# Second attention of a two-layer block: TensorE turns the rounded exponentials in place of the DMA queue

## The chip, the cores and the metric

One core of a Trainium2 chip runs the whole kernel in one launch. The metric is the device time of that launch in microseconds, the median of three runs. The engines are TensorE (PE, its weight loads are listed as PEld), VectorE (DVE), ScalarE (ACT), GpSimd (POOL) and SyncE (SP), which here only issues DMAs.

## The reference, cut to what matters

The input is x (8 batches of 100 tokens, 512 wide) with a context of 8 x 361 rows. Four stages follow each other: layer 0 attention (16 heads of 128, rope), layer 0 feed-forward with ternary weights, layer 1 attention, and a layer 1 mixture of experts. Only layer 1's attention is touched. It looks at the keys of all batches together:

```python
# h = layernorm(x) as 800 tokens; ctx as 8*361 = 2888 keys; 16 heads of 32
q = h @ Wq + bq;  k, v = split(ctx @ Wkv + bkv)
q = fake_quant_sym(q, per token and head)      # round(q / step) * step
k = fake_quant_sym(k, per key and head)
v = fake_quant_sym(v, per channel)             # one step for each of the 512 columns
p = softmax(q @ k.T * 32 ** -0.5)              # 800 x 2888 for each head
p = fake_quant_unsigned(p, per row)            # round(p / (max(p) / 255)) * step
out = x + gate * ((p @ v) @ Wp + bp)
```

The largest entry of a row of exponentials is scaled to 255, so the rounded exponentials are the integers 0 to 255. The exact row sum divides the product with v at the end.

## The kernel before, in words

Each stage is a function with its own block of five engine programs, and a block ends for all engines together. `layer1_context` projects the context in 23 chunks of 128 keys (`NK`; the last has 72) into K3T (keys on the free axis, for the scores) and Vf (keys on partitions), and gathers the maximum of |v| in `vmax` (L944). `layer1_attention` is the stage of the change.

Its unit of work `u` is one tile of 128 tokens and one head: 6 tiles of 16 heads, and a last tile of 32 tokens whose 16 heads are packed by four into 4 units, 100 units in all. The 2888 keys of a unit fall into three pieces of 1024, 1024 and 840 (`PIECE`). For each unit and piece:

- TensorE computes the scores twice: once for the row maximum (`scores_max`, L1143) and, when the maximum of all three pieces is known, again for the exponentials (`scores_exp`, the same line). Both go to the three two-bank PSUM tiles `pS`. Maxima use them in the order 0, 2, 1 and exponentials in the order 1, 0, 2, so each fill of a tile waits for the reader of the fill before: `scores_max` for an exponential, `scores_exp` for a maximum.
- VectorE reduces the maximum (`maximum`, L1386), and after the third piece `bias` works out the exponent's bias (L1393, L1398).
- ScalarE takes the exponential and rounds it to int16 in `E` (`exps`, L1336), with the sum of the unrounded values.
- GpSimd casts the integers to bf16 in `I` (L1283).
- SP issues two DMA transposes a unit, of 16 and of 7 chunks (L1075, L1077), into one of three buffers of `IT`, keys on partitions.
- TensorE multiplies the 23 chunks of `IT` with v (`values`, L1186), three units later (`LAG` = 3), into `pV`, where 16 heads lie side by side. `finish` (L1404 to L1416) divides them by the row sums.

Every engine runs its list in the order written. At step u TensorE issues, for s = 0, 1, 2: `scores_max(u + 1, s)`, `scores_exp(u, s)`, and then behind piece 0 `values(u - 3)`, and behind pieces 1 and 2 one half each of `extra(u)`. VectorE issues `maximum(u + 1, 0)`, 1 and 2 and then `bias(u + 1)`.

`extra(u)` is the small work between tiles, given to fixed heads i of a tile: the next tile's normalised rows are turned ("x", i = 0), projected to q ("q0" to "q2", i = 2, 4, 5) and the rounded q turned ("q3a", "q3b", i = 12, 15); the tile before is turned ("o", i = 3) and projected out ("y0" to "y2", i = 6, 7, 8). All of them go through the one bank `pX` in the order of the list `USES`: TensorE waits in `take` until the use before is copied out, which ScalarE does for all but the y parts, and VectorE for these. Six extras of a tile are matmuls of two halves; the other four are turns and have work in the second half only.

Ahead of the first unit, v is scaled to integers. GpSimd reduces `vmax` over partitions (L1238), VectorE works out the steps (L748, L750), then v is multiplied by the inverse steps, 7 of the 11 pairs of chunks by VectorE (L1454) and the last 4 (`AIDED`) by GpSimd (L1261), and rounded by VectorE (L1456, L1472). The first tile's q goes through the same engines in between. Last, VectorE takes the first maximum.

Of the kernel before, what the change touches and what calls it, by code (L numbers as in the profile page):

```python
# [778 lines left out]
def layer1_context(nc, env, ctxF, bkv, Wq, bq, Wp, bp):  # L779
# [3 lines left out]
    K3T, Vf, vmax = env["K3T"], env["Vf"], env["vmax"]  # L783
    with ExitStack() as ctx:
# [14 lines left out]
        k3 = sb("k3", [128, 2, H1, 3 * D1], BF16)  # L799
        stats, std, eps = sb("stats", [128, 6]), sb("std", [128, NT, 1]), sb("eps", [128, 1])  # L800
# [14 lines left out]
        next_in = sem("next_in")  # L815
# [85 lines left out]
        def _(dve):  # L901
# [17 lines left out]
            for k in range(NK + 1):  # L919
# [28 lines left out]
                dve.drain()  # L948


def layer1_attention(nc, env):
# [6 lines left out]
    K3T, V, vstep, Vf, vmax = (env[k] for k in ("K3T", "V", "vstep", "Vf", "vmax"))  # L958
# [4 lines left out]
    CUT = 16  # L963
# [8 lines left out]
    LAG, NIT = 3, 3  # L972
    with ExitStack() as ctx:
# [9 lines left out]
        vall, vinv = sb("vall", [128, D]), sb("vinv", [128, D])  # L983
# [25 lines left out]
        IT = part(NIT * NK * 64).bitcast(BF16).rearrange("p (b c q) -> p b c q", b=NIT, c=NK)  # L1009
        On, OT = part(D), part(D).rearrange("p (c q) -> p c q", c=KC)  # L1010
# [6 lines left out]
        pV, pX = ps("pV", [128, 512]), ps("pX", [128, 512])  # L1017

        pack_in, vall_ready, vstep_ready, v_scaled = sem("pack_in"), sem("vall_s"), sem("vstep_s"), sem("v_scaled")
# [43 lines left out]
        AIDED = PAIRS[7:]  # L1063

        @block.sync
        def _(sp):
            sp.wait_ge(zero_ready, 1)
            for k in range(NE + OVER):
                sp.dma_start(env["xslot"][128 * k:128 * (k + 1), :], zero[:]).then_inc(env["slots_zero"], 16)
            for u in range(NU):  # L1070
                b = u % NIT
                if u >= NIT:
                    sp.wait_ge(v_full, u - NIT + 1)
                sp.wait_ge(rounded, PARTS * u + 2)
                sp.dma_start_transpose(IT[:, b, 0:CUT, :], I[:, u % 2, 0:128 * CUT]).then_inc(it_in[b], 16)  # L1075
                sp.wait_ge(rounded, PARTS * u + 3)
                sp.dma_start_transpose(IT[:, b, CUT:NK, :], I[:, u % 2, 128 * CUT:128 * NK]).then_inc(it_in[b], 16)  # L1077
                if u == H1 * LAST - 5:

                    sp.wait_ge(qnew_ready, NT)  # L1080
                    for j in range(PACK):
                        sp.dma_start(qpack[R6 * j:R6 * (j + 1), :], qstep[0:R6, LAST % 2, PACK * j:PACK * (j + 1)])\
                            .then_inc(pack_in, 16)

        @block.tensor
        def _(pe):
            def take(use):
                if PLACE[use]:
                    pe.wait_ge(x_free, PLACE[use])

            def turn_x(t):
# [3 lines left out]
                for c in range(KC):  # L1095
                    mm = nc.tensor.transpose(pX[:, c * r:(c + 1) * r], xn[0:r, c * 128:(c + 1) * 128], ident[0:r, 0:r])
                mm.then_inc(x_full, 1)

            def project(part, lhs, w, r, chunks):
                a, b = COLS[part]  # L1100
                for c in chunks:
                    mm = nc.tensor.matmul(pX[0:r, 0:b - a], lhs[:, c, 0:r], w[:, c, a:b], start=(c == 0), stop=(c == KC - 1))
# [3 lines left out]
            def project_q(t, part, chunks=range(KC)):  # L1106
# [3 lines left out]
                project(part, xnT, wq, rows(t), chunks)  # L1110

            def project_O(t, part, chunks=range(KC)):
# [4 lines left out]
                project(part, OT, wp, rows(t), chunks)  # L1117

            def turn_q(t, j):
# [3 lines left out]
                out = pX[:].bitcast(BF16)  # L1123
# [6 lines left out]
            def turn_O(t):  # L1130
                take(("o", t))
                pe.wait_ge(O_ready, t + 1)
                for c in range(KC if t < LAST else 1):
                    mm = nc.tensor.transpose(pX[:, c * 128:(c + 1) * 128], On[:, c * 128:(c + 1) * 128], ident[:])
# [38 lines left out]

            def values(u):
                t, i, packed = spot(u)
                pe.wait_ge(it_in[u % NIT], 32 * (u // NIT + 1))
                if i == 0 and t:
                    pe.wait_ge(O_ready, t)
                for ch in range(NK):
                    n = KROWS[ch]  # L1180
                    if packed:
                        out = pV[:, 128 * i:128 * (i + 1)].rearrange("q (j d) -> q j d", d=D1)
                        rhs = V[0:n, ch, :].rearrange("k (j p d) -> k j p d", j=PACK, p=PACK)[:, :, i, :]
                    else:
                        out, rhs = pV[:, i * D1:(i + 1) * D1], V[0:n, ch, i * D1:(i + 1) * D1]
                    mm = nc.tensor.matmul(out, IT[0:n, u % NIT, ch, :], rhs, start=(ch == 0), stop=(ch == NK - 1))  # L1186
                mm.then_inc(v_full, 1)
# [26 lines left out]
            for c in range(KC):  # L1214
                mm = nc.tensor.transpose(pX[:, c * 128:(c + 1) * 128], vstep[:, c * 128:(c + 1) * 128], ident[:])
# [5 lines left out]
            for u in range(NU + LAG):  # L1221
                for s in range(PARTS):
# [14 lines left out]
        def _(pool):  # L1237
            nc.gpsimd.partition_all_reduce(vall[:], vmax[:], 128, bass.bass_isa.ReduceOp.max).then_inc(vall_ready, 1)  # L1238
# [20 lines left out]
            def scale_values(a):  # L1259
                v = Vf[:, a:a + 2, :]  # L1260
                nc.gpsimd.tensor_tensor(v, v, vinv[:].unsqueeze(1).to_broadcast([128, 2, D]), ALU.mult).then_inc(v_scaled, 1)  # L1261

            pool.wait_ge(vstep_ready, 1)
            for a in AIDED[0:2]:
                scale_values(a)
            add_bias_q(0)
            scale_values(AIDED[2])
            scale_q(0)
            scale_values(AIDED[3])
# [5 lines left out]
            for u in range(NU):  # L1275
                t, i, packed = spot(u)
                for s in range(PARTS):
                    key, keys = PIECE[s]
                    if s == 0 and u >= 2:

                        pool.wait_ge(it_in[(u - 2) % NIT], 32 * ((u - 2) // NIT + 1))
# [12 lines left out]
        def _(act):  # L1294
            def copy_extra(use):
# [4 lines left out]
                act.wait_ge(x_full, PLACE[use] + 1)  # L1300
                if name == "vT":
                    nc.scalar.copy(vT[:], pX[:].rearrange("p (c n) -> p c n", c=KC)[:, :, 0]).then_inc(x_free, 1)
                elif name in ("q0", "q1", "q2"):
                    a, b = COLS[int(name[1])]
                    nc.scalar.copy(qb[0:r, a:b], pX[0:r, 0:b - a]).then_inc(x_free, 1)
# [3 lines left out]
                elif name == "x":  # L1309
                    nc.scalar.copy(xnT[:, :, 0:r], pX[:, 0:KC * r].rearrange("p (c t) -> p c t", c=KC)).then_inc(x_free, 1)  # L1310
                    act.drain()
                    act.sem_inc(xnT_ready, 1)
                elif name == "o":

                    nc.scalar.copy(OT[:, :, 0:r], pX[:, 0:KC * r].rearrange("p (c t) -> p c t", c=KC)).then_inc(x_free, 1)
                    act.drain()
                    act.sem_inc(OT_ready, 1)
                else:
                    j, n = (0 if name == "q3a" else 1), (8 if t < LAST else H1)
                    nc.scalar.copy((Q3T if t < LAST else Q3P)[:, 8 * j:8 * j + n, :],  # L1320
                                   pX[:].bitcast(BF16)[0:96, 0:n * r].rearrange("p (r t) -> p r t", t=r)).then_inc(x_free, 1)
                    act.drain()
                    act.sem_inc(q_ready, 1)

# [15 lines left out]
            for name in ("x", "q0", "q1", "q2", "vT", "q3a", "q3b"):  # L1340
                copy_extra((name, 0))
            for u in range(NU + LAG):
                for s in range(PARTS):
                    if u < NU:
                        exps(u, s)
                    if s == 0 and u:
                        copy_extra(extra(u - 1))
            copy_extra(("o", LAST))

        @block.vector  # L1350
        def _(dve):
# [49 lines left out]
            def finish(t):  # L1401
# [604 lines left out]
```

## Time and profile before

| | |
|---|---|
| median of 3 runs | 1861.94 us (1859.92 to 1864.19) |
| profiled execution, own time | 1865.13 us |
| its span | 1863.4 us |
| mean granted TensorE clock | 0.936 of full speed |
| busy share of the span | PE 87%, PEld 49%, DVE 59%, ACT 46%, POOL 20% |
| layer 1 attention, first instruction to the next stage's | 1056.9 to 1610.0 us |

The page cuts the span into 40 slices of 46.6 us; the touched stage is slices 23 to 34. A busy PE is modelled and can overlap itself in the counts. A stretch of TensorE is given with its granted clock: 1.00 is 2.4 GHz, 0.50 is 1.2 GHz, and a number between the two is a mean over both.

### The profile page before, as it was taken

Reading aid. Unit: us, or ns where it says so; the run is one execution under the profiler, and the core shown is the slowest. Engines: PE = TensorE matmul, PEld = TensorE weight load, DVE = VectorE, ACT = ScalarE, POOL = GpSimd, SP = SyncE. Lnnn points to the kernel's source line nnn. Section 1 sums busy time; section 2 is a strip of 40 time slices with the busy share of each in tenths; the row PEclk is TensorE's granted clock in tenths of the full one; section 3 lists DMA queues with packets and bytes.
Section 4 is the critical chain, followed back from the end, with each engine's and each line's share of the span. In section 5 each row is a group of like instructions: output and inputs, shape, how many; then the busy total and the mean of one; then the engine's idle time right before and its main releaser. Section 6 shows DMA issues by size and latency. Waiting matters only on the chain. (4 is left out here: it accounts for less than half of the span.)

```text
span 1863.4 us, 26124 instructions
## 1 busy us (share of the span) xinstructions
PE 1623.6 (87%) x9011; PEld 909.9 (49%) x9011; DVE 1093.8 (59%) x2111; ACT 851.3 (46%) x1542; POOL 379.2 (20%) x399
## 2 busy tenths in 40 slices
PE   4899999999999998588999648888888898789993
PEld 1555555555555554375555413444344343547772
DVE  4564646455554644444777688888888888231112
ACT  1433343434343434341444337877878777202210
POOL 0000000000000000000000046666666666120103
PEclk9899999999999999799999868999899888799997
DMA  9100000000000000500210149889899888688974
GB/s 302 41 1 20 0 20 0 20 0 20 0 20 3 17 5 0 192 29 23 91 34 26 46 141 162 159 156 163 147 163 163 151 154 149 170 262 288 340 241 128
DMA packets 350957, 188.74 MB, mean 101 GB/s; under 512 B 306242, under 2 KB 312302, under 8 KB 350862
## 3 DMA queue, kind: packets, MB, share of 16 engines
q1 hardware_dynamic: 346574, 173.60, 38.7%
q0 software_dynamic: 4288, 13.90, 2.1%
q8 instruction: 56, 0.92, 0.2%
q14 instruction: 39, 0.32, 0.1%
HBM read 90.86 MB, written 21.23 MB: 60 GB/s over the span
## 5 line engine op out<-in xcount | busy, mean ns | idle before, releaser
L1143 PE MATMUL d_pS<-K3T,d_Q3T 96*128 96x512 bf16 (+1 forms) x1152 | 330.0, 402 | 59.1 <-DVE d_mx L1386 40.3
L1336 ACT ACTIVATE Vf<-d_pS,d_nm,d_qstep 128x1024 int16<-128x1024 f32 (+1 forms) x288 | 331.6, 1152 | 92.6 <-PE d_pS L1143 78.6
L1386 DVE TENSOR_REDUCE d_mx<-d_pS 128x1 f32<-128x1024 f32 (+1 forms) x300 | 343.4, 1156 | 50.6 <-PE d_pS L1143 46.2
L1283 POOL CAST Vf<-Vf 128x1024 bf16<-128x1024 int16 (+1 forms) x300 | 295.2, 992 | 172.3 <-ACT Vf L1336 144.9
L351 ACT ACTIVATE a_P<-a_pS,a_nm,a_qscale 100x461 f32<-100x461 f32 x128 | 94.2, 737 | 228.9 <-DVE a_nm L458 228.8
L1143 PEld LDWEIGHTS d_pS<-K3T,d_Q3T 96*128 96x128 bf16 x1152 | 87.6, 102 | 226.0 <-DVE d_mx L1386 131.6
L836 POOL MEMSET identb<- 128x128 bf16 x1 | 0.2, 204 | 862.5 <-POOLq L546 862.5
L456 DVE TENSOR_REDUCE a_mx<-a_pS 100x1 f32<-100x461 f32 x128 | 81.2, 634 | 102.6 <-PE a_pS L255 99.2
L223 PE MATMUL a_pR<-a_wq,a_xnT 128*100 128x512 f32 x256 | 120.9, 617 | 7.1 <-DVE a_qr L409 6.3
L254 PE MATMUL a_pS<-a_kT,a_qT 128*100 128x461 f32 x256 | 120.8, 553 | 4.6 <-ACT a_kT L347 2.6
L283 PE MATMUL a_pY<-a_wo,a_aT 128*100 128x512 f32 x256 | 115.8, 595 | 5.3 <-DVE a_aT L477 5.3
L1910 DVE COPY e_y<-e_pO 128x512 f32<-128x512 f32 x28 | 19.4, 692 | 147.4 <-PE e_pO L1735 147.4
L273 PE MATMUL a_pV<-a_PTs,a_v 128*128 128x400 f32 (+2 forms) x256 | 93.5, 508 | 12.6 <-ACT a_PTs L362 12.4
L1186 PEld LDWEIGHTS d_pV<-scratch,Vf 128*128 128x128 bf16 (+1 forms) x2300 | 77.1, 98 | 29.2 <-issue 7.0
L868 PE MATMUL c_pK<-scratch 128*128 128x512 f32 (+1 forms) x184 | 83.9, 599 | 3.5 <-POOL identb L838 1.8
L868 PE MATMUL c_pV<-scratch 128*128 128x512 f32 (+1 forms) x184 | 82.7, 592 | 0.0
L211 PE MATMUL a_pR<-a_wkc,a_ctx 128*128 128x512 f32 (+1 forms) x288 | 73.9, 407 | 9.3 <-DVE a_wkc L396 9.3
L1723 PE MATMUL e_pH<-e_xsT,e_w 128*128 128x128 f32 (+1 forms) x672 | 81.1, 278 | 0.0
L1186 PE MATMUL d_pV<-scratch,Vf 128*128 128x32 bf16 (+2 forms) x2300 | 78.3, 181 | 2.0 <-DMA Vf<-Vf 2.0
L1723 PEld LDWEIGHTS e_pH<-e_xsT,e_w 128*128 128x128 f32 (+1 forms) x672 | 78.0, 186 | 0.7 <-issue 0.5
L263 PEld LDWEIGHTS a_pT<-ident,a_P 100*128 100x128 f32 (+2 forms) x512 | 51.1, 147 | 52.9 <-issue 35.7
L1735 PE MATMUL e_pO<-e_w,e_hT 128*128 128x512 f32 x168 | 76.6, 593 | 0.0
(304 smaller groups left out, 2459.6 us busy)
## 6 DMA issues: line engine op xcount, KB each, us to landing
e_w<-in_w SPq DMA_DIRECT2D x28, 704.0 KB, 7.2
e_w<-in_w SPq DMA_DIRECT2D x28, 512.0 KB, 8.0
xslot<-d_zero SPq DMA_DIRECT2D x28, 256.0 KB, 3.1
e_got<-xslot SPq DMA_DIRECT2D x28, 256.0 KB, 5.1
yslot<-e_y POOLq DMA_DIRECT2D x28, 256.0 KB, 6.8
a_kr<-in_ctxT SPq DMA_DIRECT2D x8, 722.0 KB, 4.1
scratch<-in_ctxF SPq DMA_DIRECT2D x11, 512.0 KB, 3.8
e_w<-in_w SPq DMA_DIRECT2D x28, 192.0 KB, 9.3
```

What stands on the lines that cost most here:

```text
L223: mm = nc.tensor.matmul(out[0:n, :], lhs[c], rhs[c], start=(c == 0), stop=(c == KC - 1))
L254: nc.tensor.matmul(pS[h % 2][0:T, 0:KEYS0], qT[:, h, :], kT[:, h // REP, :], start=True, stop=False)
L273: mm = nc.tensor.matmul(pV[:, 0:REP * T], v_sb[0:n, c, g * HD:(g + 1) * HD], PTs[0:n, g % 2, c, :], start=(c == 0), stop=(c == 3))
L283: mm = nc.tensor.matmul(pY[0:T, :], aT[:, h, :], wo_sb[:, h, :], start=(h == 0), stop=(h == HQ - 1))
L351: nc.scalar.activation(P[:, i % 3, :], pS[i % 2][0:T, 0:KEYS0], ACT.Exp, bias=nm[:, i:i + 1], scale=qscale[:, i:i + 1], accum_out=den[:, i ...
L868: mm = nc.tensor.matmul(out[0:n, :], ctx_sb[i][:, d, 128 * c:128 * c + n], wkv[:, d, half * D:(half + 1) * D], start=(d == 0), stop=(d == ...
L1143: mm = nc.tensor.matmul(out[:, a:a + n], Q3T[:, i, :], K3T[:, i, key + a:key + a + n], start=True, stop=True)
L1186: mm = nc.tensor.matmul(out, IT[0:n, u % NIT, ch, :], rhs, start=(ch == 0), stop=(ch == NK - 1))
L1283: nc.gpsimd.tensor_copy(I[:, u % 2, key:key + keys], E[:, u % 2, key:key + keys]).then_inc(rounded, 1)
L1336: nc.scalar.activation(E[:, u % 2, key:key + keys], pE[s][:, 0:keys], ACT.Exp, bias=nm[:, u % 2:u % 2 + 1], scale=qpack[:, i:i + 1] if pac ...
L1386: nc.vector.tensor_reduce(mx[:, first + s:first + s + 1], pM[s][:, 0:PIECE[s][1]], AX, ALU.max)\
L1723: mm = nc.tensor.matmul(pH[k % 2][0:EROWS[m], 128 * m:128 * (m + 1)], w1_sb[b][:, c, m * 128:m * 128 + EROWS[m]], xsT[k % 2][:, c, :], sta ...
```

## The change

The DMA transposes are gone. TensorE turns the 23 chunks of a unit itself (`turn_e`, three parts of 8, 8 and 7 chunks, one unit after the exponentials), each part into one PSUM bank of bf16, and the bank is copied to `IT` as 512 or 448 float32 words: part 0 by ScalarE, parts 1 and 2 by VectorE. `pV` is given up for a second `pX` bank. All turns, values and extras take the two banks in turns, by their place in the longer list `USES`. A unit's product with v now goes to such a bank and ScalarE copies its 32 columns (128 in the packed tile) to a new SBUF tile `O`; `finish` reads `O`. `IT` has two buffers in place of three, and `values` runs two units behind. The halves of an extra move: the first stands at the end of step u, the second behind piece 0 of step u + 1.

Ahead of the units: the reduction of `vmax` over partitions moves into the end of the context stage, and VectorE waits for it there. GpSimd scales no values any more. VectorE scales all of them, and the first six pairs are rounded by ScalarE with two copies (to int16 and from it to bf16). SP's small loads of the packed tile's steps no longer stand behind transposes.

```diff
 # layer1_context
+            pool.wait_ge(vmax_ready, 1)                       # POOL, end of its list
+            nc.gpsimd.partition_all_reduce(vall[:], vmax[:], 128, bass.bass_isa.ReduceOp.max).then_inc(vall_ready, 1)
...
+            dve.sem_inc(vmax_ready, 1)                        # DVE, end of its list
+            dve.wait_ge(vall_ready, 1)
 # layer1_attention
-    CUT = 16
+    CUTS = ((0, 8), (8, 16), (16, NK))
-    LAG, NIT = 3, 3
+    LAG, NIT, NX = 3, 2, 2
...
-        pV, pX = ps("pV", [128, 512]), ps("pX", [128, 512])
+        pX = [ps(f"pX{i}", [128, 512]) for i in range(NX)]
...
-        USES += [extra(u) for u in range(NU + LAG) if extra(u)] + [(n, LAST) for n in ("o", "y0", "y1", "y2")]
+        for u in range(NU + LAG):
+            if 0 <= u - 1 < NU:
+                USES.append(("t0", u - 1))
+            if 0 <= u - 2 < NU:
+                USES.append(("v", u - 2))
+            if 0 <= u - 1 < NU:
+                USES += [("t1", u - 1), ("t2", u - 1)]
+            if extra(u):
+                USES.append(extra(u))
+        USES += [(n, LAST) for n in ("o", "y0", "y1", "y2")]
...
+        def columns(u, s):
+            a, b = CUTS[s]
+            return IT[:, u % NIT, a:b, :].rearrange("p r t -> p (r t)").bitcast(F32), tile((f"t{s}", u))[:, 0:64 * (b - a)]
...
-        AIDED = PAIRS[7:]
+        AIDED = PAIRS[0:6]
...
-                sp.dma_start_transpose(IT[:, b, 0:CUT, :], I[:, u % 2, 0:128 * CUT]).then_inc(it_in[b], 16)
...
-                sp.dma_start_transpose(IT[:, b, CUT:NK, :], I[:, u % 2, 128 * CUT:128 * NK]).then_inc(it_in[b], 16)
...
             def take(use):
-                if PLACE[use]:
-                    pe.wait_ge(x_free, PLACE[use])
+                if PLACE[use] >= NX:
+                    pe.wait_ge(freed(use), PLACE[use] // NX)
...
+            def turn_e(u, s):
+                take((f"t{s}", u))
+                pe.wait_ge(rounded, PARTS * u + s + 1)
+                out = tile((f"t{s}", u))[:].bitcast(BF16)
+                a, b = CUTS[s]
+                for ch in range(a, b):
+                    mm = nc.tensor.transpose(out[:, 128 * (ch - a):128 * (ch - a + 1)], I[:, u % 2, 128 * ch:128 * (ch + 1)],
+                                             identb[:])
+                mm.then_inc(x_full, 1)
+
             def values(u):
                 t, i, packed = spot(u)
-                pe.wait_ge(it_in[u % NIT], 32 * (u // NIT + 1))
-                if i == 0 and t:
-                    pe.wait_ge(O_ready, t)
+                take(("v", u))
+                for s in range(PARTS):
+                    copied(pe, (f"t{s}", u))
...
 # TensorE's loop over u, s
                     if u < NU:
                         scores_exp(u, s)
-                    if s == 0:
-                        if u >= LAG:
-                            values(u - LAG)
-                    else:
-                        extra_work(extra(u), s - 1)
+                    if s == 0 and u:
+                        extra_work(extra(u - 1), 1)
+                    if s == 1 and 0 <= u - 2 < NU:
+                        values(u - 2)
+                    if 0 <= u - 1 < NU:
+                        turn_e(u - 1, s)
+                extra_work(extra(u), 0)
...
 # ScalarE's loop
                     if s == 0 and u:
                         copy_extra(extra(u - 1))
+                    if s == 1 and 0 <= u - 2 < NU:
+                        copy_values(u - 2)
+                    if s in (0,) and 0 <= u - 1 < NU:
+                        copy_columns(u - 1, s)
...
 # VectorE's loop, end of a step
                 if u + 1 < NU:
                     maximum(u + 1, 2)
                     bias(u + 1)
+                if 0 <= u - 1 < NU:
+                    copy_columns(u - 1, 1)
+                if 0 <= u - 1 < NU:
+                    copy_columns(u - 1, 2)
```

## Rows read from the trace of the kernel before

**Rows 1.** Busy us, count, clock and DMA share: before the units, 400 us of them, a fast stretch
```profile
core 0: us, PE busy (x) PEld busy (x) DVE busy (x) ACT busy (x) POOL busy (x), PEclk, DMA share, GB/s
1057.00:1098.00 41.00, 12.13 (x54) 8.35 (x54) 31.83 (x34) 3.67 (x7) 16.86 (x8) 0.60 0.47 180
1150.00:1550.00 400.00, 351.30 (x3232) 172.68 (x3232) 340.50 (x487) 320.36 (x529) 260.27 (x264) 0.92 0.86 155
1408.00:1479.00 71.00, 61.43 (x597) 31.59 (x596) 62.10 (x90) 58.41 (x98) 47.23 (x49) 0.97 0.91 161
```
**Rows 2.** The line L1398, once a unit, from 1150 to 1550 us
```profile
L1398 DVE TENSOR_SCALAR d_nm<-d_top,d_nqstep x82: 212/214/216, 1150.5 to 1545.3; 128x1 f32<-128x1 f32 x82
```
**Rows 3.** Waits from 1150 to 1550 us: who for whom, total us, times, longest
```profile
PEld d_pS L1143 <- DVE d_mx L1386: 105.8, 184, 2.7
PEld d_pS L1143 <- ACT Vf L1336: 46.3, 86, 1.4
DVE d_mx L1386 <- PE d_pS L1143: 40.5, 89, 1.1
POOL Vf L1283 <- DMA Vf<-Vf: 14.7, 10, 2.8
```
**Rows 4.** Groups by line and shape, 1150 to 1550 us: busy us, mean ns
```profile
L1386 DVE TENSOR_REDUCE d_mx<-d_pS 128x1 f32<-128x1024 f32 x164 | 200.4, 1222 | 29.4 <-PE d_pS L1143 26.7
L1336 ACT ACTIVATE Vf<-d_pS,d_nm,d_qstep 128x1024 int16<-128x1024 f32 x164 | 197.5, 1204 | 69.7 <-PE d_pS L1143 59.6 <-POOL Vf L1283 5.4 <-issue 3.4
```
**Rows 5.** Timeline of one unit at full clock: start us, length us, engine, instruction
```profile
1193.21 1.02 DVE L1386 TENSOR_REDUCE d_mx<-d_pS 128x1 f32<-128x840 f32 x1
...
1194.52 0.84 PEld L1186 LDWEIGHTS d_pV<-scratch,Vf 128*128 128x128 bf16 x23
1194.56 0.21 DVE L1398 TENSOR_SCALAR d_nm<-d_top,d_nqstep 128x1 f32<-128x1 f32 x1
...
1194.69 3.42 DVE L1386 TENSOR_REDUCE d_mx<-d_pS 128x1 f32<-128x1024 f32 x3
...
1195.96 0.11 PEld L1143 LDWEIGHTS d_pS<-K3T,d_Q3T 96*128 96x128 bf16 x2 [0.55 <-DVE d_mx L1386]
...
1198.01 0.55 PEld L1143 LDWEIGHTS d_pS<-K3T,d_Q3T 96*128 96x128 bf16 x4
...
1198.43 0.21 DVE L1398 TENSOR_SCALAR d_nm<-d_top,d_nqstep 128x1 f32<-128x1 f32 x1
1198.67 1.23 DVE L1386 TENSOR_REDUCE d_mx<-d_pS 128x1 f32<-128x1024 f32 x1
1198.68 0.84 PEld L1186 LDWEIGHTS d_pV<-scratch,Vf 128*128 128x128 bf16 x23
```
**Rows 6.** Timeline, weight loads of bf16 turns, context stage at full clock
```profile
1037.15 0.91 PEld L852 LDWEIGHTS c_pT<-identb,c_k 128*96 128x96 bf16 x15 [0.31 <-issue]
```
**Rows 7.** Timeline: half of a query projection; two VectorE instructions back to back
```profile
1190.94 0.73 PEld L1102 LDWEIGHTS d_pX<-wq,d_xnT 128*128 128x128 f32 x4
...
1191.64 0.26 PEld L1143 LDWEIGHTS d_pS<-K3T,d_Q3T 96*128 96x128 bf16 x2
...
1214.11 0.41 DVE L1428 SCALAR_TENSOR_TENSOR X<-d_pX,gate,X 128x192 f32<-128x192 f32 x1
1214.43 0.67 DVE L1362 TENSOR_REDUCE d_amax<-d_qb 128x16 f32<-128x512 f32 x1
```
**Rows 8.** Groups of copies out of PSUM, by line, whole trace
```profile
L1910 DVE COPY e_y<-e_pO 128x512 f32<-128x512 f32 x28 | 19.4, 692 | 147.4 <-PE e_pO L1735 147.4
L1310 ACT COPY d_xnT<-d_pX 128x512 f32<-128x512 f32 x6 | 3.5, 576 | 2.1 <-PE d_pX L1096 2.1
L1320 ACT COPY d_Q3T<-d_pX 96x1024 bf16<-96x1024 bf16 x12 | 11.9, 996 | 23.2 <-PE d_pX L1126 23.2
```
**Rows 9.** Timeline between the context stage and the first unit
```profile
1053.03 0.69 DVE L946 TENSOR_TENSOR c_k<-c_rest,c_k 72x512 bf16<-72x512 f32 x1
...
1056.91 0.55 DVE L1356 TENSOR_SCALAR d_xn<-X,mv,rstd 128x512 f32<-128x512 f32 x1 [3.19 <-PEq L784]
...
1062.68 1.80 POOL L1238 PARTITION_ALL_REDUCE d_vall<-vmax  x1 [196.72 <-issue]
...
1098.35 3.29 DVE L1386 TENSOR_REDUCE d_mx<-d_pS 128x1 f32<-128x1024 f32 x3
```
**Rows 10.** Timeline at the stage's end
```profile
1595.43 1.29 PEld L1186 LDWEIGHTS d_pV<-scratch,Vf 128*128 128x128 bf16 x23 [2.27 <-DMA Vf<-Vf]
```
**Rows 11.** DMA issues: count, median us from issue to landing
```profile
Vf<-Vf SPq DMA_TRANSPOSE x200, 4.3
```

More of the change, by code:

```diff
@@ L1054, in layer1_attention, with tile, full, freed @@
         USES = [(n, 0) for n in ("x", "q0", "q1", "q2", "vT", "q3a", "q3b")]
-        USES += [extra(u) for u in range(NU + LAG) if extra(u)] + [(n, LAST) for n in ("o", "y0", "y1", "y2")]
-        PLACE = {use: n for n, use in enumerate(USES)}
+        for u in range(NU + LAG):
[8 more added lines that the diff above has]
+        USES += [(n, LAST) for n in ("o", "y0", "y1", "y2")]
+        PLACE = {use: n for n, use in enumerate(USES)}
+        def tile(use):
+            return pX[PLACE[use] % NX]
+        def full(engine, use):
+            engine.wait_ge(x_full, PLACE[use] + 1)
+        def freed(use):
+            return x_free[PLACE[use] % NX]
+        def copied(engine, use):
+            engine.wait_ge(freed(use), PLACE[use] // NX + 1)
+        def columns(u, s):
+            a, b = CUTS[s]
+            return IT[:, u % NIT, a:b, :].rearrange("p r t -> p (r t)").bitcast(F32), tile((f"t{s}", u))[:, 0:64 * (b - a)]
+        def heads_of(u):
+            t, i, packed = spot(u)
+            n = 128 if packed else D1
+            return O[:, t % 2, i * n:(i + 1) * n], tile(("v", u))[:, 0:n]
         def rows(t):
@@ L1109, in project_q @@
                     pe.wait_ge(xnT_ready, t + 1)
-                project(part, xnT, wq, rows(t), chunks)
+                project(tile((f"q{part}", t)), part, xnT, wq, rows(t), chunks)
             def project_O(t, part, chunks=range(KC)):
@@ L1116, in project_O @@
                     pe.wait_ge(wp_ready, 1)
-                project(part, OT, wp, rows(t), chunks)
+                project(tile((f"y{part}", t)), part, OT, wp, rows(t), chunks)
             def turn_q(t, j):
@@ L1122, in turn_q @@
                 pe.wait_ge(q3_ready, t + 1)
-                out = pX[:].bitcast(BF16)
+                out = tile((("q3a", "q3b")[j], t))[:].bitcast(BF16)
                 for h in range(8 if t < LAST else H1):
@@ L1309, in copy_extra @@
                 elif name == "x":
-                    nc.scalar.copy(xnT[:, :, 0:r], pX[:, 0:KC * r].rearrange("p (c t) -> p c t", c=KC)).then_inc(x_free, 1)
+                    nc.scalar.copy(xnT[:, :, 0:r], out[:, 0:KC * r].rearrange("p (c t) -> p c t", c=KC)).then_inc(freed(use), 1)
                     act.drain()
@@ L1313, in copy_extra @@
                 elif name == "o":
-                    nc.scalar.copy(OT[:, :, 0:r], pX[:, 0:KC * r].rearrange("p (c t) -> p c t", c=KC)).then_inc(x_free, 1)
+                    nc.scalar.copy(OT[:, :, 0:r], out[:, 0:KC * r].rearrange("p (c t) -> p c t", c=KC)).then_inc(freed(use), 1)
                     act.drain()
@@ L1320, in copy_extra, with copy_columns, copy_values @@
                     nc.scalar.copy((Q3T if t < LAST else Q3P)[:, 8 * j:8 * j + n, :],
-                                   pX[:].bitcast(BF16)[0:96, 0:n * r].rearrange("p (r t) -> p r t", t=r)).then_inc(x_free, 1)
+                                   out[:].bitcast(BF16)[0:96, 0:n * r].rearrange("p (r t) -> p r t", t=r)).then_inc(freed(use), 1)
                     act.drain()
                     act.sem_inc(q_ready, 1)
+            def copy_columns(u, s):
+                full(act, (f"t{s}", u))
+                if s == 0 and u >= NIT:
+                    full(act, ("v", u - NIT))
+                to, out = columns(u, s)
+                nc.scalar.copy(to, out).then_inc(freed((f"t{s}", u)), 1)
+            def copy_values(u):
+                t, i, packed = spot(u)
+                full(act, ("v", u))
+                if i == 0 and t >= 2:
+                    act.wait_ge(O_ready, t - 1)
+                to, out = heads_of(u)
+                nc.scalar.copy(to, out).then_inc(freed(("v", u)), 1)
             def exps(u, s):
@@ L1424, in add_O @@
                 a, b = COLS[part]
-                dve.wait_ge(x_full, PLACE[(f"y{part}", t)] + 1)
+                use = (f"y{part}", t)
+                full(dve, use)
                 if part == 0:
                     dve.wait_ge(xb_ready, t + 1)
-                nc.vector.scalar_tensor_tensor(X[0:r, t, a:b], pX[0:r, 0:b - a], gate[0:r, 1:2], X[0:r, t, a:b],
-                                               ALU.mult, ALU.add).then_inc(x_free, 1)
+                nc.vector.scalar_tensor_tensor(X[0:r, t, a:b], tile(use)[0:r, 0:b - a], gate[0:r, 1:2], X[0:r, t, a:b],
+                                               ALU.mult, ALU.add).then_inc(freed(use), 1)
             def moments(t):
@@ L1436, in moments, with copy_columns @@
                 nc.vector.bn_aggr(env["mv_next"][0:r, t, :], stats[0:r, :])
+            def copy_columns(u, s):
+                full(dve, (f"t{s}", u))
+                if u >= NIT:
+                    full(dve, ("v", u - NIT))
+                to, out = columns(u, s)
+                nc.vector.tensor_copy(to, out).then_inc(freed((f"t{s}", u)), 1)
             def take_extra(use):
```

105 lines of the change are left out of this document (49 added, 56 removed).

## The prediction

> **What bounds the kernel now.** I read the page's slices first, then the windows of the touched stage, then waits, then one unit's timeline. In the 400 us from 1150 to 1550 [rows 1] no engine is full: VectorE is busy 340.5 us (85%), ScalarE 320.4 (80%), TensorE 351.3 (88%, modelled), GpSimd 260.3, and the DMA engines move data 86% of the time. Line L1398 comes once a unit, 82 times from 1150.5 to 1545.3 [rows 2]: 394.8 / 81 = 4.87 us a unit. The waits [rows 3] say that this is a ring: TensorE's fills of score tiles wait for VectorE's maxima (105.8 us) and for exponentials (46.3), VectorE waits for fills (40.5). The DMA transposes hold up only GpSimd, 14.7 us in ten places. So the pace is set by how TensorE, VectorE and ScalarE hand score tiles to each other, VectorE being the fullest of the two readers (maxima of 1.22 us [rows 4]). One quick unit shows the ring bare [rows 5]: bias at 1194.56, next bias at 1198.43, 3.87 us, in which VectorE does hardly anything but three maxima (3.42 us) and the bias. The rest up to 4.87 is what extras add.
>
> **The change, part by part.**
>
> *VectorE's work.* Two copies out of PSUM are added for each unit. L1910 is the same kind with 512 columns, 0.69 us [rows 8]; back to back an instruction starts some 0.09 before the one before has ended (1214.11 + 0.41 against 1214.43 [rows 7]), so 0.60. The copy of 448 columns is not in the trace: L1428 takes 0.41 for 192 [rows 7], and from there to 0.69 for 512 is 0.9 ns a column, so 0.63, 0.54 back to back. Together 1.14 us. VectorE's busy time of a unit is now 0.851 x 4.87 = 4.15; it becomes 5.3. This alone is above 4.87: even with everything else hidden the stage gets longer.
>
> *TensorE's work.* 23 turns of 128x128 bf16 are added. Fifteen like ones start within 0.91 us at full clock [rows 6], 0.061 each: 0.49 for eight, 1.40 a unit. A score fill: the four loads from 1198.01 are followed by the values' loads at 1198.68, three matmuls later, so 0.22 for 512 columns, 0.43 a piece of 1024 and 0.35 a piece of 840; six fills are 2.42. Values take 0.84 [rows 5]. Sum 4.66 us against 3.26 now, at full clock.
>
> *ScalarE's work.* One copy of 512 columns, 0.58 [rows 8], and one of 32 columns, between nothing and that, nearer the small end: 0.2. A unit was 0.80 x 4.87 = 3.9 us and becomes 4.7. This is under every pace found below, so it costs nothing by itself.
>
> *Where they stand.* This decides. I follow one step without an extra from the end of maximum(u, 2), time 0, in the written order. VectorE: bias to the next start 0.46 (1193.21 + 1.02 to 1194.69 [rows 5]), then copy of part 1 of unit u - 2 to 1.06 (its bank is free at 1.15), copy of part 2 to 1.60, then maximum(u + 1, 0) to 2.82. TensorE: scores_exp(u, 0), then turn_e(u - 1, 0), whose bank is the one of that part 1: it waits until 1.15, done at 1.7; scores_max(u + 1, 1); now scores_exp(u, 1) needs maximum(u + 1, 0), 2.82, and starts 0.05 later. Behind it in the same queue stand values(u - 2), turn_e(u - 1, 1) and only then scores_max(u + 1, 2): 2.87 + 0.43 + 0.84 + 0.49 + 0.35 = 4.98. VectorE begins on a filled tile some 0.2 later (fill of 0.43 from 1198.01, maximum at 1198.67 [rows 5]): maximum(u + 1, 2) from 5.2 to 6.2. Maximum(u + 1, 1) was over at 4.0: VectorE stands still for 1.2 us. So the new ring is bias, two copies, maximum 0 (2.82), fill, values, turns, fill (2.16) and maximum 2 (1.2): **6.2 us** a plain unit. ScalarE's third exponential starts near 5.6 and is over before its next is filled.
>
> *Extras.* The six extras of a tile that are matmuls now wait in `take` at the end of a step for the bank of part 1, ahead of scores_max(u + 1, 0). Their step: 1.15 to the free bank; half of 0.6 to 0.7 (1190.94 to 1191.64 [rows 7]); two fills 0.86; second half 0.6; turns 0.49; two fills 0.86; values 0.84; turns 0.49; fill 0.35; maximum 1.2: 7.5 us. The four turning extras lie in the stall up to 1.15 and shift turn_e by some 0.5, of which up to 1.1 is covered. VectorE's own extra work (finish, steps, rounding, up to 1.3 us) lies in its 1.2 us of idle time; I add 0.1 for it. Mean of 16: (10 x 6.2 + 6 x 7.5) / 16 + 0.1 = 6.8 us at full clock.
>
> *The clock.* The stretch has a granted clock of 0.92 [rows 1], that is 16% of the time at 1.2 GHz. There TensorE's own work doubles: 4.66 and a share of extras of 0.6 make 10.6 us a unit, above every other engine. With 16% of the time at that: 1 / (0.84 / 6.8 + 0.16 / 10.6) = 7.2. TensorE is busy 3.9 of 4.87 us today and 5.3 of 7 then, so I see no reason for a better clock. The Trainium skill, in "TensorE: Matmul & The Clock Gate", Part 4, says that transposes don't count as activity for the clock gate; by that rule a unit's counted work would stay as it is while the unit gets longer, and the clock would be lower (the second rival below).
>
> *The removed DMAs.* GpSimd's 14.7 us go, which stood mostly beside other work; the ring above holds no DMA, so nothing more is counted. `IT` with two buffers and values two units behind bind nowhere: parts of u - 2 are copied at the end of the step before.
>
> *Before the first unit* [rows 9]. The reduction over partitions starts at 1062.68, 5.8 us after VectorE's first instruction of the stage, with nothing that holds it. After the change it can be asked for at 1053.8. Either the 5.8 us come along (done at 1061.4, and the stage then starts at about 1062 with everything behind it) or not (stage start 1057). I take the first, as the row shows the gap for this very instruction. The Trainium skill ("GPSIMD Engine Reference", 2.1) has a load of about 6 us at the first call of a freshly loaded library kernel, which agrees with 5.8. From 1062: steps 4.6 us, six multiplications of 1.2, maxima and steps of q 3.6, two pairs of 1.9, rounding of q 1.0, three pairs 5.7, the last chunk and normalise 1.7: first maximum near 1087 to 1090 against 1098.35. ScalarE's twelve copies (1024 columns, 1.0 us by L1320 [rows 8], between 0.6 and 1.3 each) end near 1083, level with the rounding of q. I take -9 us; bounds -15 and +2 (copies of 1.3 with their drains before the queries are turned).
>
> *The end.* The last values wait 2.3 us for a DMA [rows 10]; the turns on TensorE are quicker than that but come with packed values of their own: -3, bounds -5 and +3.
>
> *Sum.* 99 x (7.2 - 4.87) = +231; -9; -3: +219 us. The profiled execution took 1865.13 us (span 1863.4), the median of the runs is 3.2 lower, so 1861.94 + 219 = **2081**, I say 2080.
>
> **The rivals.**
>
> *VectorE's total is the pace.* If my order-bound waits are hidden (banks freed in time, fills ahead), a unit is 5.3 us plus the waits of today's size (0.2): 99 x 0.6 = +60, -12: 1910. For it: 5.3 is near, and a unit today is 85% VectorE. Against: scores_max(u + 1, 2) stands behind values and turns, and these behind maximum 0, with no slack in either list. 8%.
>
> *The clock falls.* If TensorE is at 1.2 GHz half of the time, 1 / (0.5 / 6.8 + 0.5 / 10.6) = 8.3 us: +340 - 12: 2190. For it: the 41 us before the units, with TensorE busy 12.1, have 0.60 [rows 1], and the new ring leaves gaps of 0.7 and 1.1 us in every unit. Against: at 1.2 GHz TensorE has no gaps left at all, which speaks for its coming back. 15%.
>
> *The other side: faster.* The DMA queue was the hidden pace. Its engines are busy 86 to 91% [rows 1], a transpose lands 4.3 us after its issue with two of them in each 4.87 us [rows 11], and GpSimd's waits for them push the exponentials. If that set the 4.87, a unit falls towards the bare ring of 3.87 [rows 5] plus VectorE's copies, of which some fill its idle 0.7 us: 4.4, 99 x -0.47 = -47, -12: 1803. It decides from the point where VectorE's busy time is under 4.87, that is if both copies together took under 0.7 us. Row L1910 gives 0.69 for one. 3%.
>
> **How the numbers follow.** Forecast with its own range (6.5 to 7.6 us a unit: 2010 to 2120) 74%, VectorE's total 8%, low clock 15%, faster 3%. The range 1985 to 2170 leaves out the first rival's middle and the faster case and reaches into the low clock. A difference under 0.2% is what these runs can't tell from none. Faster 0.03, same 0.01, slower 0.96.
>
> **What would show it.** In the changed trace: L1398 every 6.2 us in units without extras, 7.5 in those with matmuls; VectorE's maximum of 840 columns preceded by about 1.2 us of idle time for TensorE; weight loads of the first turns preceded by a wait for VectorE's copy; copies of 0.69 and 0.63 us; 23 turns in 1.4 us; first maximum about 9 us earlier. The prediction is wrong if units run at 5.5 us or less, or if the granted clock of the stage is under 0.8.

## The result and the profile after

The changed kernel takes 2016.72 us (median of 4 runs, 2010.44 to 2020.19) against 1861.89 us before (4 runs): 1.083 times as long, 95% interval 1.080 to 1.086. That is 155 us slower; 2080 was forecast, 219 slower. The profiled execution is the quickest of the four, 2010.44 us with a span of 2008.7, 145.3 longer than before. The page of the changed kernel, its totals and three of its rows by slices:

```profile
PE 1731.7 (86%) x11311; PEld 1040.9 (52%) x11311; DVE 1196.5 (60%) x2309; ACT 924.9 (46%) x1754; POOL 373.8 (19%) x395
...
DVE  5555463646456446267778887878787878541112
...
PEclk9999999999999997899996999999999999979997
DMA  9000000000000005021103000000000000087983
```

In the slices of the units (23 to 35) the DMA row is at 0 and the clock row has no dip. The windows of the changed kernel, to be put beside [rows 1] (same columns), and its bias line, beside [rows 2]:

```profile
core 0: us, PE busy (x) PEld busy (x) DVE busy (x) ACT busy (x) POOL busy (x), PEclk, DMA share, GB/s
1150.00:1700.00 550.00, 448.34 (x5222) 286.31 (x5223) 437.96 (x660) 375.51 (x704) 265.76 (x266) 0.98 0.01 2
1057.00:1098.00 41.00, 23.79 (x105) 14.71 (x105) 34.88 (x43) 25.16 (x35) 10.86 (x10) 0.59 0.45 173
```
```profile
L1458 DVE TENSOR_SCALAR d_nm<-d_top,d_nqstep x83: 212/214/216, 1155.0 to 1696.5; 128x1 f32<-128x1 f32 x83
```

82 steps in 541.5 us are 6.60 us; over all 99 from 1085.77 to 1733.55 it is 6.54, against 4.85 before. No engine is full: VectorE is busy 80% of the stretch, TensorE 82%, less than before, with more work for both. Who waits for whom (engine and line, for engine and line: us in total, times, longest), beside [rows 3]:

```profile
ACT Vf L1383 <- PE d_pS L1170: 167.4, 219, 5.1
DVE d_mx L1446 <- PE d_pS L1170: 90.1, 118, 1.7
PEld d_pS L1170 <- DVE d_mx L1446: 70.8, 107, 1.1
PEld d_pX L1129 <- DVE Vf L1504: 56.7, 30, 3.0
...
PEld d_pX L1207 <- DVE Vf L1504: 34.3, 34, 1.4
```

The last two are new: TensorE waits for VectorE's copies (L1504), in 30 matmul extras up to 3.0 us each, and in front of part 0's turns. One plain step, VectorE and then TensorE's weight loads (start, length, instruction, idle before it and for whom), beside [rows 5]:

```profile
1465.31 1.03 DVE L1446 TENSOR_REDUCE d_mx<-d_pS 128x1 f32<-128x840 f32 x1 [0.59 <-PE d_pS L1170]
1466.44 0.15 DVE L1453 TENSOR_REDUCE d_top<-d_mx 128x1 f32<-128x3 f32 x1
1466.67 0.21 DVE L1458 TENSOR_SCALAR d_nm<-d_top,d_nqstep 128x1 f32<-128x1 f32 x1
1466.80 1.21 DVE L1504 COPY Vf<-d_pX 128x512 f32<-128x512 f32 x2
1467.93 2.34 DVE L1446 TENSOR_REDUCE d_mx<-d_pS 128x1 f32<-128x1024 f32 x2
...
1471.23 1.03 DVE L1446 TENSOR_REDUCE d_mx<-d_pS 128x1 f32<-128x840 f32 x1
...
1472.58 0.21 DVE L1458 TENSOR_SCALAR d_nm<-d_top,d_nqstep 128x1 f32<-128x1 f32 x1
```
```profile
1467.53 0.45 PEld L1207 LDWEIGHTS d_pX<-identb,Vf 128*128 128x128 bf16 x8 [1.02 <-DVE Vf L1504]
1467.94 0.16 PEld L1170 LDWEIGHTS d_pS<-K3T,d_Q3T 96*128 96x128 bf16 x2
1469.19 0.11 PEld L1170 LDWEIGHTS d_pS<-K3T,d_Q3T 96*128 96x128 bf16 x2 [1.10 <-DVE d_mx L1446]
1469.43 0.84 PEld L1224 LDWEIGHTS d_pX<-scratch,Vf 128*128 128x128 bf16 x23
1470.20 0.46 PEld L1207 LDWEIGHTS d_pX<-identb,Vf 128*128 128x128 bf16 x8
1470.61 0.51 PEld L1170 LDWEIGHTS d_pS<-K3T,d_Q3T 96*128 96x128 bf16 x4
```

Read it as the ring of the prediction: bias to 1466.80, two copies, maximum 0 from 1467.93, TensorE waits for it until 1469.19, then the fill, values (1469.43), turns (1470.20), fill (1470.61), and the third maximum at 1471.23. Bias to bias 5.91 us. The three dots behind the two maxima stand for two small VectorE instructions of an extra (0.69 and 0.18 us), which lie in its idle time.

Before the units, GpSimd's and VectorE's rows of the changed kernel in order of time, beside [rows 9]:

```profile
1051.03 0.69 DVE L949 TENSOR_TENSOR c_k<-c_rest,c_k 72x512 bf16<-72x512 f32 x1
1051.90 1.81 POOL L842 PARTITION_ALL_REDUCE vall<-c_vmax  x1 [187.99 <-DVEq L951]
1054.91 0.76 DVE L1416 TENSOR_SCALAR d_xn<-X,mv,rstd 128x512 f32<-128x512 f32 x1 [3.19 <-PEq L784]
...
1082.16 3.29 DVE L1446 TENSOR_REDUCE d_mx<-d_pS 128x1 f32<-128x1024 f32 x3
```

The reduction starts 0.2 us after VectorE's last row of the context stage, without the 5.8 us of before. The first maximum is at 1082.16 against 1098.35, 16.2 earlier; 2.0 of it was there when the stage began.

The 145.3 us of the span, from the starts of the bias line and of the next stage: units 647.8 - 480.1 = +167.7; first bias 1085.77 against 1101.96, -16.2; last bias to the next stage 25.8 against 28.0, -2.2; the last stage 249.3 against 253.3, -4.0, which the change does not touch.

### The profile page after: what moved, and what is told of

The parts are those of the page before. It is cut to its first block and busy times, and to the rows that moved or that the text cites. A ratio compares the mean times of both kernels' runs of the same rounds, so it can differ in the third digit from the quotient of the medians.

```text
span 2008.7 us, 31630 instructions
## 1 busy us (share of the span) xinstructions
PE 1731.7 (86%) x11311; PEld 1040.9 (52%) x11311; DVE 1196.5 (60%) x2309; ACT 924.9 (46%) x1754; POOL 373.8 (19%) x395
## 3 DMA queue, kind: packets, MB, share of 16 engines
q1 hardware_dynamic: 45774, 98.21, 14.7%
## 5 line engine op out<-in xcount | busy, mean ns | idle before, releaser
L1170 PE MATMUL d_pS<-K3T,d_Q3T 96*128 96x512 bf16 (+1 forms) x1152 | 307.7, 376 | 31.7 <-DVE d_mx L1446 27.3
L1207 PE MATMUL d_pX<-identb,Vf 128*128 128x128 bf16 x2300 | 179.3, 220 | 23.6 <-DVE Vf L1504 23.5
L1207 PEld LDWEIGHTS d_pX<-identb,Vf 128*128 128x128 bf16 x2300 | 136.9, 98 | 72.5 <-DVE Vf L1504 45.6
L1170 PEld LDWEIGHTS d_pS<-K3T,d_Q3T 96*128 96x128 bf16 x1152 | 92.8, 99 | 130.6 <-DVE d_mx L1446 89.4
L1504 DVE COPY Vf<-d_pX 128x512 f32<-128x512 f32 x200 | 121.2, 647 | 5.7 <-PE d_pX L1207 5.4
L1224 PEld LDWEIGHTS d_pX<-scratch,Vf 128*128 128x128 bf16 (+1 forms) x2300 | 74.0, 96 | 24.9 <-ACT d_qb L1337 4.2
```

The costliest lines, as they stand in the source:

```text
L1170: mm = nc.tensor.matmul(out[:, a:a + n], Q3T[:, i, :], K3T[:, i, key + a:key + a + n], start=True, stop=True)
L1207: mm = nc.tensor.transpose(out[:, 128 * (ch - a):128 * (ch - a + 1)], I[:, u % 2, 128 * ch:128 * (ch + 1)], identb[:])
L1504: nc.vector.tensor_copy(to, out).then_inc(freed((f"t{s}", u)), 1)
```

## The experiments

Pace is the mean distance between the starts of the bias line over the 99 steps of a profile; "plain" is its most frequent value in steps without matmul extras; clock is the granted clock from 1150 to 1550 us. e5 (10 executions) and e6 (4) have intervals; all other variants are single executions. The kernel before took 1855.96 to 1860.52 us where it ran once beside them, and 1859.86 (median of 13, 1855.17 to 1867.10) beside e5, e6 and e8. Executions of one kernel spread over 10 us (changed), 12 (before) and 14 (e5), so a difference of less than about 10 us between single executions shows nothing by itself; the lengths of the steps, which repeat from tile to tile, are read beside it.

| kernel | time, us | pace, us | plain, us | clock |
|---|---|---|---|---|
| before | 1861.9 | 4.85 | 3.9 to 4.2 | 0.92 |
| changed | 2016.7 | 6.54 | 5.91 | 0.99 |
| e1 values early | 2053.9 | 6.91 | 5.34 | 0.97 |
| e2 extras late | 1979.9 | 6.19 | 5.91 | 0.99 |
| e6 both moves | 2001.4 | 6.41 | 5.34 | 0.99 |
| e4 ScalarE copies two parts | 1924.9 | 5.58 | 5.32 | 1.00 |
| e9 that, and extras late | 1918.8 | 5.57 | 5.32 | 1.00 |
| e12 ScalarE copies all | 1905.2 | 5.43 | 4.78 | 1.00 |
| e3b few turns | 2016.1 | 6.56 | 5.52 | 0.84 |
| e13 part 0 turned twice | 2031.1 | 6.73 | 5.91 | 0.99 |
| e10 before, two reads added | 1938.5 | 5.62 | 4.87 | 0.87 |
| e8 before, no transposes | 1854.0 | 4.79 | 3.9 to 4.2 | 0.94 |
| e5 before, prelude only | 1850.2 | 4.91 | 3.9 to 4.2 | 0.92 |

**Is it the order on TensorE? e1, values early.**

```diff
-                    if s == 1 and 0 <= u - 2 < NU:
-                        values(u - 2)
                     if 0 <= u - 1 < NU:
                         turn_e(u - 1, s)
+                    if s == 0 and 0 <= u - 2 < NU:
+                        values(u - 2)
```


> The changed kernel, with values(u - 2) issued behind the turns of piece 0 instead of behind the second exponential fill. Theory (a ring: bias, two copies, maximum 0, fill, values, turns, fill, maximum 2): in plain units TensorE has idle time before maximum 0 is done, so the values' 0.6 us leave the ring: 5.9 to about 5.3 us in the ten plain units of a tile, nothing in the six with matmul extras, where TensorE works without a pause: 10/16 x 0.6 x 99 = 37 us less, near 1978. Rival, VectorE's or TensorE's total work is the pace: same work, so 5.9 us stays and the time is 2010 to 2020.

Plain steps fell to 5.34 as the ring says, but the kernel came to 2053.9, 37 slower instead of 37 faster. Only three of the sixteen steps of a tile reach 5.34. The bank of the values is the one that an extra has just filled, and with the values right behind it TensorE now waits for that extra's copy. The loads of a step with a turn of q, in the trace of this kernel:

```profile
1417.68 0.45 PEld L1207 LDWEIGHTS d_pX<-identb,Vf 128*128 128x128 bf16 x8
1419.41 0.64 PEld L1224 LDWEIGHTS d_pX<-scratch,Vf 128*128 128x128 bf16 x23 [1.27 <-ACT d_Q3T L1352]
```

I had costed the moved instruction and not its `take`. Steps with a turning extra went from 5.9 or 6.1 up to 6.5 to 7.3, and the first two matmul steps of a tile from 7.4 and 7.2 up to 8.1 and 8.0.

**Is it the wait in front of the extras? e2.** Both halves of an extra behind piece 0 of the next step:

```diff
                     if s == 0 and u:
+                        extra_work(extra(u - 1), 0)
                         extra_work(extra(u - 1), 1)
...
-                extra_work(extra(u), 0)
```


> The changed kernel, with both halves of a matmul extra behind piece 0 of the next step, so that scores_max(u + 1, 0) no longer stands behind the wait for VectorE's copy. Theory: plain units stay at 5.9, the matmul units fall from 7.4 to about 6.5: 38 x 0.85 = 32 us less, near 1984. Rival, the extras cost TensorE's time wherever they stand: no change, 2010 to 2020.

1979.9: 37 less than the changed kernel's median, plain steps unchanged, matmul steps 6.3 to 6.5 and one of 7.3, for 7.2 to 8.8. The wait was real, 99 x (6.54 - 6.19) = 35 of the 167 us of the units.

**Both together, e6.**

> The changed kernel with both moves: values behind the turns of piece 0, and both halves of an extra behind piece 0 of the next step. Theory: plain units 5.3 (then also VectorE's sum of work), matmul units 6.5: 37 + 32 = 69 us less, near 1947. Rival, VectorE's idle time can't be used: less than 40 in all.

2001.4 (ratio to before 1.075, 1.071 to 1.079): 15 less and not 69, for e1's reason; plain steps 5.34, those with extras 6.4 to 8.2. There is a second reason, in both kernels: at 5.34 VectorE is nearly full, with 0.22 us of idle time in a step of e6's trace. Its own small work no longer hides: the step of a tile in which it rounds q (0.95 us) takes 6.05, where the changed kernel's takes 5.91. That plain steps reach 5.34 with the same work refutes VectorE's or TensorE's total work as the pace of the changed kernel; but from there on VectorE's total is the limit.

**How much is VectorE's share of the copies? e4 and e12.** ScalarE copies parts 0 and 1 (`if s in (0, 1)`), or all three; VectorE's `copy_columns` calls go.

> The changed kernel, with parts 0 and 1 copied by ScalarE and only part 2 by VectorE. Theory: one copy of 0.6 us leaves the ring, and the bank of part 1 is free early: plain units 5.3 to 5.4, matmul units 6.7, about 60 us less, near 1957; ScalarE becomes about as full (5.3 us a unit). Rival, TensorE's total is the pace: no change, 2010 to 2020. Rival, ScalarE is now too full and delays the fills: 2000 or more.

> The changed kernel with all three parts copied by ScalarE. If only the ring through VectorE counted, a plain unit would be 4.7 us and the kernel at 1860. Theory: the ring is that short, but ScalarE's own work is then 5.4 us a unit and takes over: plain units 5.4 to 5.6, 1925 to 1945, no better than with two parts on ScalarE (1925). Rival, ScalarE's copies can hide: under 1900.

e4: 1924.9, plain steps 5.32: one copy of 0.6 out of the ring. The fall in all was 92 and not 60, because in matmul steps the bank of part 1 is free before TensorE asks (5.3 to 5.9 and one of 6.6, for 7.2 to 8.8). e12: 1905.2, under the expected 1925 to 1945. Plain steps take 4.78, near the 4.7 of the short ring, but only two of the sixteen do; the others take 4.9 to 6.6, and the mean is 5.43. ScalarE was expected to stop at 5.4 and does not; in its own list (trace of e12) nothing is idle from one third exponential to the next:

```profile
1407.16 1.07 ACT L1383 ACTIVATE Vf<-d_pS,d_nm,d_qstep 128x840 int16<-128x840 f32 x1
1408.11 0.22 ACT L1383 ACTIVATION_READ_ACCUMULATOR Vf<-d_pS,d_nm,d_qstep 128x1 f32 x1
1408.20 0.55 ACT L1362 COPY Vf<-d_pX 128x448 f32<-128x448 f32 x1
1408.62 1.24 ACT L1383 ACTIVATE Vf<-d_pS,d_nm,d_qstep 128x1024 int16<-128x1024 f32 x1
1409.72 0.23 ACT L1383 ACTIVATION_READ_ACCUMULATOR Vf<-d_pS,d_nm,d_qstep 128x1 f32 x1
1409.81 0.62 ACT L1362 COPY Vf<-d_pX 128x512 f32<-128x512 f32 x1
1410.28 1.26 ACT L1383 ACTIVATE Vf<-d_pS,d_nm,d_qstep 128x1024 int16<-128x1024 f32 x1
1411.38 0.25 ACT L1383 ACTIVATION_READ_ACCUMULATOR Vf<-d_pS,d_nm,d_qstep 128x1 f32 x1
1411.47 0.23 ACT L1370 COPY Vf<-d_pX 128x32 f32<-128x32 f32 x1
1411.54 0.65 ACT L1362 COPY Vf<-d_pX 128x512 f32<-128x512 f32 x1
1412.01 1.13 ACT L1383 ACTIVATE Vf<-d_pS,d_nm,d_qstep 128x840 int16<-128x840 f32 x1
```

From 1407.16 to 1412.01 are 4.85 us. The durations of the ten instructions between add up to 6.32; each starts before the one ahead has ended, by about 0.1 to 0.18. I had added durations. ScalarE is thus as full in this step as the ring is long, and which of the two sets the 4.78 stays open.

**e9, ScalarE's two parts with the extras late.**

> Two parts copied by ScalarE and both halves of an extra behind piece 0 of the next step. Theory: with the bank of part 1 freed early by ScalarE, the first half had no wait left to lose, so nothing more is gained: 1917 to 1933. Rival, the two gains add up (92 + 34): 1890.

1918.8, in the expected range; the pace is that of e4 to 0.01 us. The gain of e2 and a part of e4's are the same wait.

**The copies alone, without any turn: e10.** In the kernel before:

```diff
                     bias(u + 1)
+                if 1 <= u and u + 1 < NU:
+                    nc.vector.tensor_reduce(idle[:, 0:1], zero[:, 0:512], AX, ALU.max)
+                    nc.vector.tensor_reduce(idle[:, 1:2], zero[:, 0:448], AX, ALU.max)
```


> The kernel before, with two VectorE instructions of the copies' length (maxima over 512 and 448 words in SBUF, read by nothing, 0.69 and 0.62 us) behind each bias, where the change puts its copies; TensorE's work is as before. Theory: they lie in the ring of the kernel before too, but the values and turns don't: plain units from 3.9 to 4.2 up to 5.0, the mean from 4.87 to 5.4 to 5.6: +50 to +70 us, near 1920. So VectorE's part of the loss is 40%, the rest is TensorE's order. Rival, VectorE's total work is what counts: 5.3 a unit, +45, and the changed kernel's other 110 us are something else. Rival, VectorE has slack: under +20. On the clock: if a slower pace raises it, 0.96 or more in the stage; if it is the turns, 0.92 or less.

1938.5, +78 us beside 1860.5: a little over the range. The clock also fell, from 0.92 to 0.87, which may be the excess; the two were not separated. Plain steps take 4.87, 0.7 to 1.0 us more, for 1.14 us of work, and less than the 5.3 of the rival. VectorE's two instructions behind the bias thus cost about half of what the change cost, with nothing added to TensorE.

**The turns: e3b, one for each part, and e13, part 0 twice.**

```diff
-                for ch in range(a, b):
+                for ch in range(a, a + 1):                                                     # e3b
+                for ch in (*range(a, b), *range(a, b)) if s == 0 else range(a, b):             # e13
                     mm = nc.tensor.transpose(out[:, 128 * (ch - a):128 * (ch - a + 1)], ...
```


> The changed kernel with one turn for each part in place of 8, 8 and 7; the copies read that chunk's 64 words again and again, so they move as many words as before, but the product with v is not the reference's. Theory of the ring: seven turns of part 1 leave it, 0.4 us, plain units 5.5; matmul units lose those of part 0 as well and come to 6.6. About 55 us less at an unchanged clock, 1955. Rival, VectorE alone sets the pace: no change. On the clock: if turns count as TensorE's activity, the granted clock of the stage (0.98) falls to 0.92 or lower and takes back 15 us or more; if they don't count, it stays at 0.98.

> The changed kernel with the eight turns of part 0 issued twice (the second time over the first, same values): 0.45 us more of TensorE's work in each unit. Theory of the ring: in plain units they lie in TensorE's idle time before maximum 0 is done, which stays at 5.91 us; in the six matmul units of a tile TensorE has no such time and they cost 0.45 each, 37 x 0.45 = 17 us: 2030 to 2038, with a granted clock of 0.98 or more. Rival, TensorE's total work is the pace: 0.45 in every unit, 2060.

e13: 2031.1, in the expected range, plain steps 5.91 to the hundredth, matmul steps up by 0.3 to 0.45, steps with a turning extra by 0.2 at most: TensorE has slack in plain steps and none in the matmul ones. e3b: the most frequent plain step is 5.52 as expected, but the kernel takes 2016.1 and not 1955: nothing is gained by leaving 20 of 23 turns out. The windows of e3b from 1150 to 1550, the same columns as above:

```profile
1150.00:1550.00 400.00, 307.94 (x2535) 157.95 (x2534) 311.96 (x474) 268.94 (x506) 191.85 (x192) 0.84 0.00 1
```

The granted clock is 0.84 for 0.99. Matmul steps, where TensorE is the ring, took 6.5 to 9.6 us. All waits and copies are the changed kernel's, so the turns keep the clock up here, and in this one execution that is worth as much as they cost. Whether other work of TensorE in their place would do the same was not run.

**Was the DMA queue the pace? e8.** The kernel before without its transposes; SP's loop goes, and waits for a transpose become `pe.wait_ge(rounded, PARTS * u + 3)` or none.

> The kernel before with its DMA transposes left out (the product with v reads a buffer of zeros; every wait for a transpose becomes a wait for the cast). Theory: no DMA is in the ring, units stay at 4.8 to 4.87: 1855 to 1862, and the clock stays at 0.92 in the stage. Rival, the DMA queue sets the pace of the kernel before: units fall to 4.4, 1815. Rival on the clock, the transfers are what lowers it: 0.97 or more.

1854.0 beside a median of 1859.9: about six us less, which one execution cannot tell from none; pace 4.79, clock 0.94. The first four steps of most tiles have the same lengths as before to 0.01 us (4.17, 4.87, 5.65, 3.87), and the later ones vary from tile to tile in both. The DMA queue did not set the pace, and without its traffic the clock is 0.02 higher, where the changed kernel's is 0.07 higher.

**The prelude by itself: e5.**

> The kernel before with only the change's work ahead of the units: the reduction over partitions at the end of the context stage, values scaled by VectorE alone, six pairs rounded by ScalarE. Theory: the first maximum comes 14 to 16 us earlier as in the changed kernel, the units stay at 4.87: 1846 to 1848. Rival: the gain is only seen because the units behind it are slower, or the reduction's 5.8 us gap comes back with the DMA transposes: 1852 to 1856.

1850.2 (10 runs, 1841.2 to 1855.1), ratio to before 0.9933, 0.9912 to 0.9955: about 12 us faster, the fastest kernel here, and between the expected 1846 to 1848 and the rival's 1852 to 1856, so in neither range. Its rows:

```profile
1053.12 1.80 POOL L842 PARTITION_ALL_REDUCE vall<-c_vmax  x1 [187.90 <-DVEq L951]
...
1056.13 0.76 DVE L1360 TENSOR_SCALAR d_xn<-X,mv,rstd 128x512 f32<-128x512 f32 x1 [3.19 <-PEq L784]
...
1084.53 3.30 DVE L1390 TENSOR_REDUCE d_mx<-d_pS 128x1 f32<-128x1024 f32 x3 [1.04 <-PE d_pS L1148]
```

The first maximum is 13.8 us earlier, and the 5.8 us gap is gone here too, with the transposes in place. The gain of the kernel is some 2 us less than that. The profiled execution is the slowest of the ten, with a pace of 4.91 for 4.85, so its trace can't show where these 2 us go.

## Why the prediction came out as it did

The direction, the ring and its members were right, and the range held the time; the clock was not as forecast, and two errors of size partly cancel (plain units 0.3 us too long, matmul units 0.2 too short). Point by point:

- *VectorE's total of 5.3 us forbids a gain.* Right: the copies took 0.68 and 0.61 us (forecast 0.69 and 0.63), and VectorE is busy 80% of 6.60 us, 5.3 a unit.
- *Plain units 6.2.* Measured 5.91. The mis-sized term is the values' 0.84. That row [rows 5] is a queue of weight loads that starts while the fill before it still streams. In the ring, from the fill's loads at 1469.19 to the turns' at 1470.20, fill and values take 1.01, where I had 0.43 + 0.84 = 1.27. The idle time of VectorE ahead of the third maximum is 0.84 to 0.95 in plain steps, not 1.2, for that reason. The turns are a little quicker too: 0.41 from the first load of eight to the next fill's (1470.20 to 1470.61), where I had 0.49.
- *Matmul units 7.5.* Measured 7.17 to 7.39 for four, 8.19 and 8.84 for the two last of a tile: VectorE's steps of q lie in the first of these, and in the second TensorE stands still for some 2.5 us before the extra, and then the granted clock is 0.50 (1.2 GHz) from 1460 to 1462 us:

```profile
1458.69 0.81 PE L1129 MATMUL d_pX<-wp,Vf 128*128 128x160 f32 x4 [2.53 <-DVE Vf L1504]
...
1459.34 1.87 PE L1170 MATMUL d_pS<-K3T,d_Q3T 96*128 96x512 bf16 x4
```

  Four matmuls of this form take 1.03 at 1462.87. Mean 7.7. The mean at full clock, 6.8, was 6.6.
- *The clock stays at 0.92.* **This step failed.** It rose to 0.98, and with it the stage is at its full-clock pace of 6.6 and not at 7.2: 0.4 of the 0.64 us a unit by which I was too high, 40 of the 63 us of the units. I had reasoned from TensorE's busy share, which did fall, 88% to 82%. e3b, e10 and e13 show what moves it: with fewer turns 0.84, with VectorE slowed and no turns 0.87, with turns 0.99. The turns hold the clock here; a slower ring without them loses it.
- *The clock falls, 2190.* Refuted: the clock rose, and taking 20 of 23 turns away lowered it from 0.99 to 0.84. The Trainium skill ("TensorE: Matmul & The Clock Gate", Part 4) says that transposes don't count as busy time for the clock gate in the way that other matmuls do. For these bf16 turns the measurement decides against it.
- *The prelude, -9.* It was -14 by e5's first maximum, within the bounds given. The gap of 5.8 us, which I had carried along, didn't come along: behind a wait in the context's block the reduction starts at once. The Trainium skill ("GPSIMD Engine Reference", 2.1) puts a load of about 6 us at the first call of a freshly loaded kernel. That it took place during the wait would fit; no run here shows it.
- *The rivals.* VectorE's total (1910) is refuted by 20% of idle time in VectorE and by e1, whose plain steps fall to 5.34 with the same work; the DMA queue as the pace (1803) by e8.

What stays open is how the loss divides. The changed kernel takes 166 us more than e5, which has the same prelude. VectorE's two reads in the kernel before cost 78 us, turns with all copies on ScalarE (e12) 55 against e5, and the wait in front of extras 37 (e2): 170 in all. They come close to 166, but the clock differs between these kernels (0.87 to 1.00) and nothing shows that the three don't overlap, so that the match is no proof.

## What to carry to other kernels

In a ring of in-order engines, cost an added instruction by what stands behind it until the ring closes; spare time of an engine elsewhere in the period doesn't help. When an instruction moves, follow its waits for a buffer as well: e1 moved the right work out of the ring and lost by the bank that it then waited for. And before taking work off a queue whose engines are busy 86 to 91% of the time, look whether anything waits for it: here, within the units, only GpSimd did, 14.7 us, and leaving the transposes out altogether gained about six. The part of this change worth keeping is the prelude (e5).

## What the runs showed of the hardware

- The granted clock did not follow TensorE's busy share: 0.92 with TensorE busy 88% and no turns, 0.98 with 82% and 23 turns of 128x128 bf16 a unit, 0.84 with 77% and 3 turns. The busy share is itself larger at a low clock (the four matmuls of a fill took 1.87 us for 1.03), but the kernel before is busy 87% in a stretch at 0.97 too (1408 to 1479 us).
- Turns of 128x128 bf16 follow each other at about 0.05 us: eight loads fill 0.45 us (1467.53), and the next fill's first load starts 0.41 us after the first of them (1467.94).
- VectorE's copy of 512 float32 words from PSUM takes 0.68 us and holds the next instruction up for 0.6; ScalarE's takes 0.58 in the changed kernel; in e12's full list it takes 0.62 and holds the next up for 0.47 (1409.81 to 1410.28).
- A reduction over partitions that stood first in a stage started 5.8 us late; behind a wait at the end of the stage before, it started 0.2 us after VectorE's last row there (1051.03 + 0.69, and GpSimd's at 1051.90).
